# Bias operands padded to 128 rows, and carried edge rows formed with the whole selection matrix

**Profiler page.** How to read it: one execution, slowest core, us unless ns; L and a number is a source line. 1 busy time by engine, 2 the same in 40 slices (tenths; PEclk the granted TensorE clock), 3 DMA queues, 4 the chain that set the end, 5 groups by cost and what they waited for, 6 DMA issues and landing times. The chain is left out here.

```text
span 2627.8 us, 42406 instructions
## 1 busy us (share of the span) xinstructions
PE 2131.8 (81%) x12041; PEld 1495.2 (57%) x12041; DVE 1878.1 (71%) x5169; ACT 1560.3 (59%) x3752; POOL 1568.2 (60%) x1289
## 2 busy tenths in 40 slices
PE   2599999997799999996999899977799999200575
PEld 2466666665566666664666677754566666100453
DVE  5699999989888888874999766678865665301543
ACT  0588888886568777765887777754455554100121
POOL 0888888858888888627784766511211110476487
PEclk9699999998799999997999999987999999655555
DMA  1345454534355544535776565632434443311353
GB/s 26 91 145 159 152 157 153 154 113 73 93 129 147 151 138 129 156 124 148 215 220 193 168 190 175 189 113 85 131 121 128 132 128 114 86 42 35 85 153 103
DMA packets 232922, 344.36 MB, mean 131 GB/s; under 512 B 68279, under 2 KB 86224, under 8 KB 232691
## 3 DMA queue, kind: packets, MB, share of 16 engines
q1 hardware_dynamic: 178291, 303.36, 37.6%
q0 software_dynamic: 54400, 38.30, 7.1%
HBM read 168.31 MB, written 173.55 MB: 130 GB/s over the span
## 5 line engine op out<-in xcount | busy, mean ns | idle before, releaser
L721 POOL TENSOR_TENSOR db_rs<-db_ve,half 128x4 f32<-128x4 f32 x98 | 129.7, 1324 | 510.7 <-DVE db_ve L788 510.4
L78 ACT ACTIVATE da_h<-da_x,da_nm,da_rs 128x128 f32<-128x128 f32 x784 | 322.4, 490 | 66.2 <-DVE da_nm L72 65.5
L482 POOL TENSOR_TENSOR da_rs<-da_ve,half 128x4 f32<-128x4 f32 x294 | 314.5, 1082 | 65.4 <-DVE da_ve L615 62.6
L99 PE MATMUL db_pa<-w,db_c1t 128*128 128x130 f32 x1568 | 235.6, 294 | 0.0
L412 DVE BATCH_NORM_STATS2 da_st<-da_x 128x6 f32<-128x256 f32 x588 | 223.1, 421 | 8.2 <-DMA da_x<-in_x_dram 5.9
L563 PE MATMUL da_p<-ident,da_h 128*128 128x128 f32 x1176 | 173.0, 286 | 63.1 <-DVE da_x L650 36.6
L768 PE MATMUL db_pa<-db_ht,w 128*128 128x512 f32 x392 | 205.2, 649 | 20.5 <-ACT db_ht L736 20.5
L99 PEld LDWEIGHTS db_pa<-w,db_c1t 128*128 128x128 f32 x1568 | 197.2, 196 | 24.6 <-issue 1.6
L516 ACT ACTIVATE da_ht<-da_p 128x512 f32<-128x512 f32 x294 | 168.4, 595 | 44.8 <-PE da_p L563 42.1
L563 PEld LDWEIGHTS da_p<-ident,da_h 128*128 128x128 f32 x1176 | 143.1, 148 | 81.4 <-DVE da_h L66 37.4
L2296 POOL DMA_INDIRECT src<-t,e_at x100 | 121.0, 1210 | 106.8 <-POOLq L401 71.0
(11 more groups left out here) (335 smaller groups left out, 5898.5 us busy)
## 6 DMA issues: line engine op xcount, KB each, us to landing
t<-db_g SPq DMA_DIRECT2D x97, 260.0 KB
da_x<-in_x_dram SPq DMA_DIRECT2D x98, 256.0 KB, 3.1
db_x<-t SPq DMA_DIRECT2D x98, 256.0 KB
t<-da_h SPq DMA_DIRECT2D x97, 256.0 KB, 3.6
t<-da_x SPq DMA_DIRECT2D x97, 256.0 KB, 4.3
out_dram<-db_out SPq DMA_DIRECT2D x97, 256.0 KB
l_x<-dst_rows SPq DMA_DIRECT2D x50, 224.0 KB
third<-p_vs SPq DMA_DIRECT2D x25, 448.0 KB
```

What stands on the lines that cost most here:

```text
L78: last = act.activation(out[:, j, :], x[:, j, :], ACT.Relu, bias=nm[:, j:j + 1], scale=rs[:, j:j + 1])
L99: last = pe.matmul(pa[:, j, 0:D + 2], ct[:, c, j, :], w.w4[:, c, :], start=False, stop=j % 2 == 1 and c == w.C3 - 1)
L482: pool.tensor_tensor(at(RS, u)[:, :], at(VE, u)[:, :], w.half[:, 0:TG], ALU.pow).then_inc(rstd_ready[k], 1)
L721: pool.tensor_tensor(at(RS, u)[:, :], at(VE, u)[:, :], w.half[:, 0:TG], ALU.pow).then_inc(rstd_ready, 1)
```

**Timings so far.**

| what | value |
|---|---|
| time, median of 3 runs | 2626.64 us (2625.63 to 2631.67) |
| profiled execution: its own time, its span | 2629.5 us, 2627.8 us |
| busy in the span: TensorE matmul, weight load, VectorE, ScalarE, GpSimd | 81%, 57%, 71%, 59%, 60% |
| mean granted TensorE clock, share of 2.4 GHz | 0.888 |
| bias matmuls, 3 rows (L89, L95, L1477, L2227) | 319, 196, 100, 50 |
| carry matmuls, 1 column (L1691, L1902, L2214), two instructions each | 100, 100, 100 |
| mean weight load, one instruction: carry (L1691), its neighbour of 126 columns (L1678) | 81 ns, 194 ns |

**Computes.**

```python
edge_index = jnp.stack([src, dst])
h = jnp.maximum(_layernorm(x), 0.0)
x = x + L0(h)     # attention: xp = h @ W; out = segment_sum(xp[src] * w, dst) + bias; 0.5 z + 0.7 silu(z)
h = jnp.maximum(_layernorm(x), 0.0)
x = x + L1(h)     # relu([h, segment_sum(edge_attr, dst)] @ W1 + b1) @ W2 + b2
h = jnp.maximum(_layernorm(x), 0.0)
x = x + L2(h)     # leaky_relu((h + segment_sum(h[src], dst)) / (1 + max(count, 1)) @ W.T + b)
h = jnp.maximum(_layernorm(x), 0.0)
x = x + L3(h)     # two attention convolutions (4 heads of 64, then 1 of 128), leaky_relu, + h
```

**Modification.** The bias operands (ones, bias_parts, b0_parts, b4_parts) get 128 partitions in place of 3; the rows from 3 on are zeroed in the bias, once, by GpSimd in the prologue, and the bias matmuls contract over 128 rows. The carry matmuls take all 126 columns of the selection matrix as weights in place of column 0, PC gets 126 partitions, and ScalarE reads row 0 of it as before. In the prologue VectorE waits for the identity matrix, and with it for the zeroing, somewhat earlier.

```diff
 def bias_rows(pe, w, R, out, k):
-    pe.matmul(out, w.ones[:, 0:R], w.bias_parts[:, k, None, :].to_broadcast([3, TG, D]), start=True, stop=False)
+    pe.matmul(out, w.ones[:, 0:R], w.bias_parts[:, k, None, :].to_broadcast([P, TG, D]), start=True, stop=False)
 ...
 def project_back(pe, w, pa, ct):
-                  w.b4_parts[:, None, :].to_broadcast([3, 2, D + 2]), start=True, stop=False)
+                  w.b4_parts[:, None, :].to_broadcast([P, 2, D + 2]), start=True, stop=False)
 ...
 def load_weights(nc, ctx, a):
-    w.b4_parts = sb("b4_parts", [3, D + 2], BF16)
-    w.b0_parts = sb("b0_parts", [3, D + 2 * H0], BF16)
+    w.b4_parts = sb("b4_parts", [P, D + 2], BF16)
+    w.b0_parts = sb("b0_parts", [P, D + 2 * H0], BF16)
-    w.ones = sb("ones", [3, P], BF16)
-    w.bias_parts = sb("bias_parts", [3, 3, D], BF16)
+    w.ones = sb("ones", [P, P], BF16)
+    w.bias_parts = sb("bias_parts", [P, 3, D], BF16)
 ...
             pool.memset(w.ones[:, :], 1.0)
+            pool.memset(w.b4_parts[:, :], 0.0)
+            pool.memset(w.bias_parts[:, :, :], 0.0)
+            pool.memset(w.b0_parts[:, :], 0.0)
 ...
-            dve.tensor_copy(w.bias_parts[:, :, :], parts_sum[:, :, :])
-            dve.memset(w.b0_parts[:, D:D + 2 * H0], 0.0)
-            dve.tensor_copy(w.b0_parts[:, 0:D], parts_sum[:, 0, :])
+            dve.tensor_copy(w.bias_parts[0:3, :, :], parts_sum[:, :, :])
+            dve.tensor_copy(w.b0_parts[0:3, 0:D], parts_sum[:, 0, :])
 ...
 def layers01(nc, w, e, sm, edge_attr, t2, ready):
-    PC = fl.ps("pc", [1, 4 * D], 1)[0]
+    PC = fl.ps("pc", [Q, 4 * D], 1)[0]
 ...
-                act.activation(at(EA, v)[0:1, k, :], PC[:, 0:D], ACT.Copy).then_inc(ce_ready, 1)
+                act.activation(at(EA, v)[0:1, k, :], PC[0:1, 0:D], ACT.Copy).then_inc(ce_ready, 1)
 ...
-                pe.matmul(PC[:, 0:D], e.sel[:, t, 0:1], at(EA, u)[:, j, :], start=True, stop=True)\
+                pe.matmul(PC[:, 0:D], e.sel[:, t, :], at(EA, u)[:, j, :], start=True, stop=True)\
                     .then_inc(ce_done, 1)
```

More of the change, by code:

```diff
@@ L224, in link @@
                 chain.upto(chain.add(ins))
+            dve.wait_ge(ident_step, 2)
             link(dve.memset(lrest[:, 0, D:D + 2], 0.0))
@@ L236, in _ @@
                                               in1=lsum[:, :, :], op0=ALU.mult, op1=ALU.add))
-            dve.tensor_copy(w.b4_parts[:, :], lsum[:, 0, :])
-            dve.wait_ge(ident_step, 2)
+            dve.tensor_copy(w.b4_parts[0:3, :], lsum[:, 0, :])
             for k, bias in enumerate((b0, b1b, w.b2)):
@@ L1477, in project @@
                 pe.matmul(PV[:, 2 * half:2 * half + 2, 0:width], w.ones[:, 0:Q],
-                          w.b0_parts[:, None, 0:width].to_broadcast([3, 2, width]), start=True, stop=False)
+                          w.b0_parts[:, None, 0:width].to_broadcast([P, 2, width]), start=True, stop=False)
                 for j in (2 * half, 2 * half + 1):
@@ L1868, in stage @@
                     past(act, agg_done, TG * (v + 1 - 5))
-                act.activation(at(HS, v)[0:1, k, :], PC[:, 0:D], ACT.Copy).then_inc(c_ready, 1)
+                act.activation(at(HS, v)[0:1, k, :], PC[0:1, 0:D], ACT.Copy).then_inc(c_ready, 1)
             return stage
@@ L1901, in stage @@
                 past(pe, c_ready, t)
-                pe.matmul(PC[:, 0:D], e.sel[:, t, 0:1], at(HS, u)[:, j, :], start=True, stop=True)\
+                pe.matmul(PC[:, 0:D], e.sel[:, t, :], at(HS, u)[:, j, :], start=True, stop=True)\
                     .then_inc(c_done, 1)
@@ L2121, in layer3_first @@
     PV = fl.ps("pv", [P, C3, 2, P], 1)[0]
-    PC = fl.ps("pc", [1, 2 * W3], 1)[0]
+    PC = fl.ps("pc", [Q, 2 * W3], 1)[0]
     own_loaded, m_loaded, g_stored = fl.sems("own_loaded", 3), fl.sems("m_loaded", 3), fl.sems("g_stored", 3)
@@ L2165, in stage @@
                 act.wait_ge(ms_ready, (t + 1) // TG + 1)
-                act.activation(at(M3, (t + 1) // TG)[0:1, (t + 1) % TG, :], PC[:, 0:W3], ACT.Copy).then_inc(c_ready, 1)
+                act.activation(at(M3, (t + 1) // TG)[0:1, (t + 1) % TG, :], PC[0:1, 0:W3], ACT.Copy).then_inc(c_ready, 1)
             return stage
@@ L2213, in stage @@
                 past(pe, c_ready, t)
-                pe.matmul(PC[:, 0:W3], e.sel[:, t, 0:1], at(M3, u)[:, j, :], start=True, stop=True).then_inc(c_done, 1)
+                pe.matmul(PC[:, 0:W3], e.sel[:, t, :], at(M3, u)[:, j, :], start=True, stop=True).then_inc(c_done, 1)
                 if j % 2 == 0:
```

**Predicted.** TensorE was taken to bound most of the span, with VectorE as close to its limit from 200 to 400 us. Of 183 us saved on TensorE, stage shares summing to 102 us reach the end: about 2525 us, range 2470 to 2585.

**After the run.** Faster: a run takes 4.1% less time than it did.

The kernel takes 2523.78 us (median of four runs, 2519.55 to 2528.66) against 2627.97 us, a ratio of 0.9593 with a 95% interval of 0.957 to 0.9616. The profiled execution has a span of 2522.2 us, 105.6 us shorter.

The account below looks back on a forecast made before the run.

Parts of the forecast that it names:

- these shapes lose time at their edges: TensorE, around bias and carry matmuls: 0.09 us lost on either side of a carry; with full shapes the loss goes.
- the carry's longer weight load (194 ns for 81): TensorE's carries: the full-width weight load takes longer but should hide behind the matmul before it, as its neighbours' do.
- Any change of shape: TensorE: the array seems to empty whenever its tile's shape changes, about 0.19 us lost around each odd matmul.
- The way to 2650 us: Loss from bf16/f32 change or weight switch stays; a third of 66 us of carry loads shows; chance of slower 0.04.
- The price of 0.19 us for such a matmul: TensorE: 665 bias matmuls and 300 carries, 965 x 0.19 = 183 us of its time.
- The share that reaches the end, by stages: Up to 600 us 15 of 50; to 800, 4 of 13; to 1200, 25 of 36; to 1700, 28 of 38; to 2300, 30 of 47.
- VectorE holds the first 600 us: Up to 600 us VectorE leaves only some 3%, so 15 of 50 us there count.
- the 28 us from 1200 to 1700 us: Stage from 1200 to 1700 us: 28 of 38 us of TensorE's gain was counted as reaching the end.
- from 1700 to 2300 us 30 of 47 us would arrive: Stage from 1700 to 2300 us: 30 of 47 us of TensorE's gain counted; TensorE shows no idle time from 2000 to 2200.

**Why the prediction was right in its total and wrong in some of its parts.**

The main cause of the measured 104 us: 965 matmuls of a small shape between full ones (665 biases of 3 rows, 300 carries of one column) each cost TensorE some 0.29 us, because the weight load into and out of such a matmul did not run beside the matmul before it; with full shapes this is gone. Putting the 3-row biases back alone gave back 64 us, the one-column carries alone 28.5 us. From one bias to the next in the second dense pass it went from 1.31 to 1.01 us. With biases over 64 rows it was 1.31 us again, and the kernel took 2587.57 us, the same as with 3 rows (2587.84 us).

The Trainium skill has a rule that fits, on the page "TensorEngine Tiling (Array Packing)", section "Key Properties": "Changing tiling mode (not just tile) drains the TensorE"; its list of modes, under "Available Configurations", has tiles of 128, 64 and 32 rows or columns. The runs agree with it, though no trace shows the mode itself: 64 rows among 128 cost as much as 3, one column among 126 or 128 costs too, and 126 or 100 among 128 do not (0.22 us from start to start for 126, a full run's 0.89 us ahead of 100).

Step by step, the forecast of 2525 us (range 2470 to 2585) against 2523.78 us:

- That these shapes lose time at their edges, that full shapes lose nothing, and that the carry's longer weight load (194 ns for 81) hides behind the matmul before it: right. The traces show 0.22 us where it was 0.31 and 0.42, and the longer loads start ahead of their matmuls. Any change of shape, as the prediction had it, was too wide: 126 and 100 among 128 cost nothing. The way to 2650 us, that the loss comes from bf16 beside f32 or from the weight switch, falls too: both are still there with full shapes, at no cost.
- The price of 0.19 us for such a matmul: too small by a third. It was read from the gap before and the gap after the carry. A third piece of 0.10 us lay inside the merged run of instructions that follows (0.99 us for eight, now 0.89); that the missing head start of that run's loads makes it is a reading of the load rows. The next start behind the run would have shown it, and the bias's own gaps of 0.42 and 0.32 us, against 0.22 between full matmuls, already came to 0.30. With 0.29 us, 965 such matmuls make an estimated 280 us of TensorE's time, not 183; its busy time fell by 233 us.
- The share that reaches the end, by stages: wrong. The forecast had 44 us by 1200 us and 58 after. Measured were 11.5 us by the end of the first block (1171 us) and 92 from there to 2248 us. Only the 28 us from 1200 to 1700 us came as forecast (26). With the old shapes put back in the first block alone, the kernel took 2533.71 us, some 10 us more than with the whole change.
- That VectorE holds the first 600 us: half right. VectorE is busy 440 of 460 us, from 100 to 560 us, with and without the change. But relieving it by 56 us (statistics over 32 of the 128 features) moved the whole kernel only from 2524 to 2519 us. GpSimd was as full: in the 460 us it had 389 us of work, 48 us of "issue" ahead of its gathers, in which it waited for nothing that the profile shows, and 18.5 us of waiting. When its power operations (median 1.02 us) were replaced by multiplications (median 0.21 us) as well, the kernel took 2368 us, and the old shapes in the first block then cost 121 us instead of 10. So the first block's gain was hidden by the two engines together. GpSimd was not relieved alone, and a multiplication also shortens each group's wait for GpSimd, so how the limit is split between them is open. "Busy" alone did not say it: "issue" counts as idle in the page.
- That from 1700 to 2300 us 30 of 47 us would arrive: too careful. Beside layer3_first, the edge flow of the second dense pass, from 1890 to 2248 us, TensorE was full (356.74 of 358 us) and stayed so, and that stretch alone gave 56 us for its 202 such matmuls, 0.28 us each, nearly their whole price.

That the total came out is in part luck: the price was too small and the share of it that reaches the end too large (102 of 183 us forecast, 104 of an estimated 280 measured), and the two errors cancelled.

**What to carry to other kernels.**

Where matmuls of few contraction rows (3 and 64 were run) or of one column of weights stand between full ones, pad them to the full tile with zero rows, or with columns that nobody reads: here that took 104 us (4%) off a kernel, and the padded matmuls stand 0.22 us from their neighbours like full ones. Price such a matmul from the start of the full matmul before it to the start of what comes after the next run, against the same stretch of full matmuls, and not by its own two gaps. Count the gain only where TensorE is the engine that bounds: here 519 of the 965 gave some 10 us, as other engines held that block. To tell whether another engine is full, add its "issue" time to its work: GpSimd, busy 389 of 460 us, had only 18.5 us of waiting.

**What the runs showed that was not expected.**

- A matmul over 64 rows among ones of 128 costs as much as one over 3 rows: 1.31 us from bias to bias in both, 1.01 us with 128. A pair with 100 rows and 100 columns among 128 costs nothing.
- The loss is larger behind such a matmul (0.20 us) than ahead of it (0.09 us).
- GpSimd's power of 128x4 elements has a median of 1.02 us, a multiplication of the same elements one of 0.21 us.
- From 100 to 560 us TensorE's mean granted clock is 0.99 of 2.4 GHz before and 0.95 after, where it waits more (435 and 384 us busy of 460). With VectorE and GpSimd lighter it was 0.99 from 100 to 480 us, at 348 us busy of 380.
